# A layer with attention and eight experts: the experts' first bias carried by a constant factor in the gathered rows, and the first stage rearranged

## The diff under test

A normalised row sums to zero, so its first feature is minus the sum of the others. The change leaves that feature out of the transposed row and puts a constant 1.0 in its place after the other 127. The weights for it are built on the chip in a new step: the first feature's row of weights is subtracted from the other 127 rows, the bias takes the 128th, and the result is stored to device memory and loaded from there by the expert tiles. The value half gets 1 added as well. The bias matmul of the value half, the bias operand of the gate half's activation, and the gate biases in the second weights' rows go. The dense branch's last bias (`b2`) moves from a matmul in every `ff_down` into the experts' second bias. In the first stage the statistics are taken batch by batch, and other work is moved: the split of the second weights, two resets, the second half's choice, the undoing of the second norm. A few matmuls whose results are not used are put into TensorE's stream (`stay_warm`).

```diff
-    RX, ..., DT = 5
+    DT = 4
+    XC, IC, WC = 1, D + 1, D + 2
+    ewf = nc.dram_tensor("expert_first", (NE, P, H2), F32).ap()
...
+            def load_fold(e):                                    # SyncE
+                q = e % 2
+                free_wait(sp, fold_out[q], 16 * (e // 2))
+                sp.dma_start(fold_rows[q], ew1[e]).then_inc(fold_in[q], 16)
+                sp.dma_start(fold_base[q][0:P - 1, :], ew0[e:e + 1, :].broadcast_to([P - 1, H2])).then_inc(fold_in[q], 16)
...
+            for e in range(NE):
+                sp.wait_ge(s("folded"), e + 1)
+                sp.dma_start(ewf[e], fold_rows[e % 2]).then_inc(fold_out[e % 2], 16)
+                if e + 2 < NE:
+                    load_fold(e + 2)
...
-                sp.dma_start(ew_ring[:, u, :], ew1[bass.ds(e, 1)]...
+                sp.dma_start(ew_ring[:, u, :], ewf[bass.ds(e, 1)]...
-                sp.dma_start(w2_ring[:, u, :], ew2g[bass.ds(e, 1)]...
+                sp.dma_start(w2_ring[:, u, :], ew2[bass.ds(e, 1)]...
...
+            def second_rows(i):                                  # GpSimd
+                cs = ROUTES[i][1]
+                bs = slice(i * NBATCH // 2, (i + 1) * NBATCH // 2)
+                g.iota(ids[:, bs, :], ..., base=TOKENS + i * NBATCH // 2 * SEQ, channel_multiplier=TPB)...
+                g.tensor_copy(xn_rows[:, cs, WC], top[:, 8, cs]).then_inc(s("second_rows"), 1)
+                pool.wait_ge(s("second_rows"), 2 * i + 2)
...
                 if k == 1:
-                    g.memset(br_ring[:, :, :], 0.0).then_inc(s("c_ring"), 1)
-                    for q in range(4):
-                        pool.wait_ge(list_dma[q], list_count(q, NT))
-                    g.iota(ids, ...)
-                    g.tensor_copy(xn_rows[:, :, D + 1], top[:, 8, :]).then_inc(s("second_rows"), 1)
                 for c in range(NT):
+                    if k == 1 and c % HALF == 0:
+                        second_rows(c // HALF)
...
             def swish(n):                                        # ScalarE
-                for f in range(2):
-                    last = a.activation(sg[:, n % 2, f * MT:(f + 1) * MT], banks[:, 2 + n % 2, f * MT:(f + 1) * MT],
-                                        ACT.Gelu_apprx_sigmoid, bias=w2_ring[:, n % RW, 2 * D + f:2 * D + f + 1])
-                last.then_inc(s("sg_ready"), 1)
+                a.activation(sg[:, n % 2, :], banks[:, 2 + n % 2, :], ACT.Gelu_apprx_sigmoid).then_inc(s("sg_ready"), 1)
...
-            norm_batches(0, 1)                                   # VectorE
-            norm_batches(1, 2)
+            for t_ in range(TPB):
+                stat(0, t_)
+            moments_of(0)
...
-            norm_batches(2, 3)
-            apply_batch(1)
-            fold_cols()
-            norm_batches(3, 5)
-            fold_parts()
-            apply_batch(2)
-            norm_batches(5, 7)
-            for b in (3, 4):
-                apply_batch(b)
-            norm_batches(7, 8)
-            for b in (5, 6, 7):
-                apply_batch(b)
+            moments_of(2)
+            fold_cols()
+            apply_batch(1)
+            fold_parts()
+            for b in range(3, NBATCH):
+                moments_of(b)
+                apply_batch(b - 1)
+            apply_batch(NBATCH - 1)
...
-            split_weights()
-            for i in range(2):
-                v.memset(reset[i], 1.0).then_inc(s("reset_set"), 1)
+            undo_second_norm()
+            split_weight(0)
             dve.wait_ge(s("gates_ready"), NBATCH // 2)
-            first_best(0)
+            best(0, gates[:, ROUTES[0][1], :])
+            count(0)
+            mask_first(0)
             gate_gap(0)
             for h in range(2):
                 split_a(0, h)
-            slots(0, 0)
+            slots(0, 3)
             gate_weights(0)
-            dve.wait_ge(s("gates_ready"), NBATCH)
-            first_best(1)
-            gate_gap(1)
             feature_q(0, 0)
             feature_k(0, 0)
-            slots(1, 7)
             feature_q(0, 1)
             feature_k(0, 1)
-            gate_weights(1)
+            dve.wait_ge(s("gates_ready"), NBATCH)
+            best(1, gates[:, ROUTES[1][1], :])
...
+            def fold(e):
+                q = e % 2
+                dve.wait_ge(fold_in[q], 32 * (e // 2 + 1))
+                v.tensor_tensor(fold_rows[q], fold_rows[q], fold_base[q], ALU.subtract).then_inc(s("folded"), 1)
...
             def dve_step(b, ff, att, proj, more, split):
                 if att:
                     mask_kv(b + 1)
+                for e in range(2 * (b + 1), min(2 * (b + 1) + 2, NE)):
+                    fold(e)
+                if b == -1:
+                    count(1)
+                    mask_first(1)
...
+            rest = {-1: rest_of_first, 0: second_best, ...}      # rest_of_first: split_weight(1), slots(1, 7), gate_gap(1)
...
+            def stay_warm(place, n):                             # TensorE
+                for _ in range(n):
+                    mm(place, ident[:, :], ident[:, :], start=True, stop=True)
...
             def ff_down(b, h, fs=range(NF)):
-                if 0 in fs:
-                    mm(banks[:, bank, :], ones_b[:, 0:P], bias_2[:, :, :].rearrange("p c n -> p (c n)"),
-                       start=True, stop=False)
...
-            rank(0, 0)
+            rank(0, 3)
             pe.wait_ge(s("gates_ready"), NBATCH - 1)
             project_q(0, 0)
-            project_q(0, 1)
             pe.wait_ge(s("slots_ready"), 1)
             project_kv(0, 0)
+            project_q(0, 1)
...
             def rows_up(n):
-                if n == 0:
-                    pe.wait_ge(s("kf_ready"), QN - 1)
+                if n < 2:
+                    pe.wait_ge(s("qf_ready"), QN - 1 + n)
+                if n == 1:
+                    pe.wait_ge(s("res_done"), 2 * MID)
...
                 for f in range(2):                               # expert_up, the value half
                     for i, (w_, x_) in enumerate(PARTS):
-                        mm(banks[:, 4 + n % 2, f * MT:(f + 1) * MT], w1_split[:, n % RS, w_, FE + f * P:FE + (f + 1) * P],
-                           xT_p[:, n % RT, x_, :], start=(i == 0), stop=False)
-                    last = mm(banks[:, 4 + n % 2, f * MT:(f + 1) * MT], br_ring[:, u, f * P:(f + 1) * P],
-                              ones_b[:, :], start=False, stop=True)
+                        last = mm(banks[:, 4 + n % 2, f * MT:(f + 1) * MT],
+                                  w1_split[:, n % RS, w_, FE + f * P:FE + (f + 1) * P], xT_p[:, n % RT, x_, :],
+                                  start=(i == 0), stop=(i == 2))
```

More of the change, by code:

```diff
@@ L128, in layer_kernel @@
         first_b = sb("first_b", [P, NE], BF16)
-        reset = [wqkv_raw[:, i * NT * NE // 4:(i + 1) * NT * NE // 4].bitcast(BF16) for i in range(2)]
-        reset.append(sb("reset", [P, NE * NT], BF16)[:, :])
+        reset_all = sb("reset_all", [P, NE * NT], BF16)
         num = sb("num", [P, NE])
@@ L166, in layer_kernel @@
         tile_s = masked[:, :, :].rearrange("p c e -> p (c e)")[:, 0:4 * NM].rearrange("p (a j) -> p a j", a=4)
-        er_rows = flat_ring[:, 3 * ROWB:3 * ROWB + ROWB // 2].bitcast(BF16)
+        er_rows = er_all[:, 3 * D:7 * D // 2].bitcast(BF16)
+        fold_rows = [ew_ring[:, 2 * q, :] for q in range(2)]
+        fold_base = [ew_ring[:, 2 * q + 1, :] for q in range(2)]
         with nc.sbuf_tensor("aT_all", [P, NT * P], F32) as aT_all:
@@ L200, in layer_kernel @@
         ring_in = [s(f"ring_in_{u}") for u in range(RW)]
+        fold_in, fold_out = ew_in[0:2], ring_in[0:2]
+        FOLD_IN, FOLD_OUT = 32 * (NE // 2), 16 * (NE // 2)
         list_dma = [s(f"list_dma_{q}") for q in range(4)]
         back_dma = [s(f"back_dma_{q}") for q in range(4)]
-        y_in = [[s(f"y_in_{k}_{b}") for b in range(NBATCH)] for k in range(2)]
+        BY_DMA = (3, 4, 5)
+        y_in = [[s(f"y_in_{0 if b in BY_DMA else k}_{b}") for b in range(NBATCH)] for k in range(2)]
         a_t = (bb, x1)
@@ L283, in _ @@
             sp.wait_ge(s("tile_x_ready"), 2)
+            for q in range(2):
+                sp.wait_ge(fold_out[q], FOLD_OUT)
             def load_weights(n, e):
@@ L431, in rows_norm @@
                 last.then_inc(s("xn_pool"), 1)
+            g.iota(first_b[:, :], pattern=[[CAP // P, NE]], base=0, channel_multiplier=0,
+                   allow_small_or_imprecise_dtypes=True).then_inc(s("c_first"), 1)
+            resets = ((reset_all[:, :], NT), (reset_half, NT // 2))
+            for rows, n in resets:
+                g.memset(rows, 1.0).then_inc(s("c_reset"), 1)
+            pool.wait_ge(s("c_reset"), 2)
+            for rows, n in resets:
+                g.memset(rows.rearrange("p (e c) -> p e c", c=n)[:, :, 0:1], 0.0).then_inc(s("c_reset"), 1)
             for b in range(NBATCH):
                 roots(b)
-            g.iota(first_b[:, :], pattern=[[CAP // P, NE]], base=0, channel_multiplier=0,
```

(114 more changed lines are left out.)

160 lines of the change are left out of this document (83 added, 77 removed).

## What the kernel has to compute

```python
xn = layernorm(x)                                  # mean 0 over the 128 features of a token
# attention branch: a = layernorm(xn)*g1+be1; q, k, v = a @ qkv_w + qkv_b; linear attention with elu+1;
#   y = xn + attention @ out_w + out_b; y + gelu(layernorm(y)*g2+be2 @ w1 + b1) @ w2 + b2
gate = xn @ gate_w                                 # 8 experts
weights, sel = top_k(gate, 2); weights = softmax(weights)
h = einsum('ecd,td->tec', dense_1_w, xn) + dense_1_b      # c: 512 columns, gate and value interleaved
g, v = clip(h[..., 0::2], None, 9), clip(h[..., 1::2], -9, 9)
h = g * sigmoid(1.702 * g) * (v + 1)
y = einsum('edf,tef->ted', dense_2_w, h) + dense_2_b
out = x + attention_branch + sum over the two chosen experts of weight * y
```

## Where the time went without the edit

| what | value |
|---|---|
| time, median of 3 | 510.47 us (509.87 to 512.44) |
| profiled execution | 508.22 us, span 506.2 us |
| busy share: TensorE, VectorE, ScalarE, GpSimd | 91%, 77%, 66%, 67% |
| TensorE busy, 230 to 300 us (experts) | 69.98 of 70 us, granted clock 1.00 |
| TensorE busy, 40 to 60 and 60 to 80 us | 15.18 (granted clock 0.84) and 14.40 of 20 us |
| TensorE busy, 220 to 230 us | 7.69 of 10 us, granted clock 0.66 |
| longest wait of the experts' first transposes, for gathered rows | 4.6 us |
| row scatter on GpSimd, 128 indirect DMAs | 966 ns median each, from 49.1 to 217.6 us |
| of these the last of the first list and the first of the second | chain of waits: a DMA from 131.20 us, the next scatter at 134.47 us |
| result scatter on GpSimd, 142 indirect DMAs | 981 ns shortest, 1486 ns longest |

### Its profile

The page is one execution under the profiler, slowest core; times in us unless marked ns, Lnnn a source line. Parts: engine busy times, 40 slices in busy tenths (PEclk is TensorE's granted clock), DMA queues, the critical chain, the costliest instruction groups (busy, mean ns, idle before and its releaser), DMA issues.

```text
span 506.2 us, 11732 instructions
## 1 busy us (share of the span) xinstructions
PE 461.1 (91%) x3576; PEld 423.4 (84%) x3592; DVE 391.4 (77%) x1003; ACT 333.7 (66%) x761; POOL 339.7 (67%) x335
## 2 busy tenths in 40 slices
PE   2689569899899999959999999999999999999987
PEld 2588458778788898859999999999999999887976
DVE  6989688886969786677777777777787778359885
ACT  2587959595756556676767777777777777646332
POOL 8698777777777777715787878778778677702100
PEclk9999799999999999979999999999999999999999
DMA  8400111111141121535777676868687876077952
GB/s 276 132 3 2 53 55 53 50 55 53 45 134 54 53 74 56 159 102 154 217 223 225 200 236 185 249 203 250 183 254 206 242 210 213 18 277 187 231 221 83
DMA packets 47191, 74.42 MB, mean 147 GB/s; under 512 B 9197, under 2 KB 29561, under 8 KB 47130
## 3 DMA queue, kind: packets, MB, share of 16 engines
q1 hardware_dynamic: 37626, 53.47, 34.6%
q0 software_dynamic: 9504, 20.21, 13.1%
HBM read 51.17 MB, written 23.39 MB: 147 GB/s over the span
## 4 chain that ended last, share of the span: by engine, by line
PE 55%; POOL 23%; issue 9%; DVE 6%; DMA 5%; ACT 1%; POOLq 0%; DVEq 0%; SPq 0%; ACTq 0%
POOL expert_rows L446 23%; PE banks L1498 13%; PE banks L1474 11%; PE banks L1484 10%; DMA expert_rows<-xn_rows,slot_u 4%; PE banks L1362 4%; PE banks L1486 4%; PE banks L1461 3%; PE banks L1234 2%; PE banks L1345 2%; DVE stats L729 2%; PE banks L1500 2%; PE banks L1224 1%; PE banks L1298 1%; PE banks L1313 1%
## 5 line engine op out<-in xcount | busy, mean ns | idle before, releaser
L446 POOL DMA_INDIRECT expert_rows<-xn_rows,slot_u x128 | 128.3, 1002 | 40.8 <-issue 38.4
L1498 PE MATMUL banks<-w_ring,hs 128*128 128x128 f32 x568 | 82.9, 282 | 0.5 <-DVE hs L1183 0.5
L1152 DVE TENSOR_TENSOR w_split<-ew_ring,w_split 128x512 fp32r<-128x512 f32 x71 | 49.1, 692 | 39.4 <-ACT w_split L636 35.2
L477 POOL DMA_INDIRECT expert_out<-bb,xg_first x48 | 56.7, 1181 | 30.3 <-ACT bb L677 13.6
L1498 PEld LDWEIGHTS banks<-w_ring,hs 128*128 128x128 f32 x568 | 75.4, 193 | 1.6 <-DVE hs L1183 0.7
L1484 PE MATMUL banks<-xT_p,w_split 128*128 128x256 f32 x426 | 71.6, 297 | 0.0
L1474 PE MATMUL banks<-xT_p,w_split 128*128 128x256 f32 x426 | 68.9, 298 | 0.6 <-DVE xT_p L1170 0.5
L477 POOL DMA_INDIRECT expert_out<-bb,x x46 | 54.4, 1182 | 14.7 <-issue 12.2
L477 POOL DMA_INDIRECT expert_out<-bb,ek x48 | 53.3, 1110 | 16.2 <-issue 11.9
L1484 PEld LDWEIGHTS banks<-xT_p,w_split 128*128 128x128 f32 x426 | 61.7, 194 | 0.0
L666 ACT ACTIVATE ysb<-banks,w_ring 128x256 f32<-128x256 f32 x142 | 60.0, 484 | 1.3 <-PE banks L1474 1.2
(11 more groups left out here) (217 smaller groups left out, 908.1 us busy)
## 6 DMA issues: line engine op xcount, KB each, us to landing
ew_ring<-in_ew SPq DMA_DIRECT2D x71, 256.0 KB
w_ring<-in_ew2g SPq DMA_DIRECT2D x71, 129.0 KB
x_all<-in_src SPq DMA_DIRECT2D x8, 512.0 KB, 4.3
out<-x_all SPq DMA_DIRECT2D x7, 512.0 KB, 4.3
xg_first<-expert_rows SPq DMA_DIRECT2D x24, 132.0 KB
ek<-expert_rows SPq DMA_DIRECT2D x24, 132.0 KB
x_all<-expert_out POOLq DMA_DIRECT2D x6, 512.0 KB, 9.0
x<-expert_rows SPq DMA_DIRECT2D x23, 132.0 KB
```

What stands on the lines that cost most here:

```text
L446: g.indirect_dma_start(xs, bass.IndirectOffsetOnAxis(ap=index, axis=0), src, None)\
L477: g.indirect_dma_start(ye, bass.IndirectOffsetOnAxis(ap=xg[n % RX][:, t, D:D + 1].bitcast(U32), axis=0), yo[:, n % RY, t, :], None, bounds ...
L1152: v.tensor_tensor(w1_split[:, n % RS, 1, :], ew_ring[:, n % RW, :], w1_split[:, n % RS, 0, :], ALU.subtract).then_inc(s("w1_low"), 1)
L1498: mm(banks[:, 6 + n % 2, t * D:(t + 1) * D], hs[:, n % 2, c * MT + t * P:c * MT + (t + 1) * P], w2_ring[:, u, c * D:(c + 1) * D], start=(c ...
```

## On the chip

New time over old: 0.9904, so faster.

| what | before | changed kernel |
|---|---|---|
| time, median | 510.55 us (4 runs) | 505.6 us (4 runs, 505.13 to 506.35) |
| ratio to the kernel before | | 0.9904, 95% interval 0.9878 to 0.993 |
| profiled execution, span | 508.22, 506.2 us | 505.63, 503.8 us |
| busy: TensorE, VectorE, ScalarE, GpSimd | 91, 77, 66, 67% | 89, 78, 62, 65% |
| start to the first expert matmul | 223.56 us | 231.96 us (+8.4) |

What follows compares the result with a forecast made beforehand. It took TensorE, with GpSimd as full, to bound the expert stage, and the row scatter the front. Gains of 9 + 7 + 1.5 = 17.5 us gave about 493 us, between 483 and 503.

Steps and rivals of the forecast that it cites:

- Expert stage: Expert tiles: without two bias matmuls a tile, 9 of a possible 17 us gained, about 2.84 us a tile.
- the 17 us: Expert stage on TensorE: the full gain over 71 tiles if each needs 2.72 us instead of 2.96 us.
- That limit: Expert stage on GpSimd: two result scatters of 0.98 and 1.36 us, 0.30 us ahead of each, fill 2.94 us a tile.
- The front: Everything before the experts: 7 us gained in all, with the row scatter as the chain of waits.
- eight VectorE operations: Attention before the experts: what the folds add on VectorE, set against the front's gains; no separate time given.
- What the prediction feared of the fold: Part of the strongest way to a slower kernel, about 514 us: VectorE's folds take back the first stage's gain; slower 0.03.
- The earlier start of the row scatter: First stage: feeding TensorE batch by batch and dropping work ahead of the first choice gives an estimated 5 us.
- The drain of the row scatter between the two lists: Row scatter before the experts: the drain between its lists goes, some 2 us.
- The end: End of the kernel: 1.5 us gained from the last batches' bias products and the looser sums.
- the ten bias products taken out of the attention: Attention on TensorE: ten bias products of 512 columns go, at twice 0.12 us each about 2.4 us.
- the warming matmuls put in: Before the experts on TensorE: they add some 3 us, thought to fall in idle time.

## Review

### Why the prediction was wrong

The measured time is 505.6 us, 12.6 us above the predicted 493 us. The prediction added up 9 us from the expert stage, 7 us from all that runs before it (the front) and 1.5 us from the end. The terms, one by one:

1. **Expert stage, predicted -9 us, measured -9.9 us.** Right in size, for a wrong reason, so by luck. Two bias products of 256 columns fewer a tile do save 0.25 us (2.96 to 2.71 us a tile). The prediction then took 8 of the 17 us away because GpSimd's two result scatters fill 2.94 us of a tile, and counted on 2.84 us a tile. That limit did not hold: the longer scatter, 1.36 us before, came down to 1.12 us, and most tiles follow at 2.71 us. What was lost instead is in long tiles, among them every eighth, when SyncE loads the numbers of eight tiles into registers and issues no DMA for 2.7 us, so that the next weights come late. With four at a time, and the broadcast row split as in point 2, the stage fell by 3 us, from 205.7 to 202.6 us; the rest of the loss is open.

2. **The front, predicted -7 us, measured +8.4 us. This is the step that failed**, and it makes up more than the whole difference. The prediction counted the fold (the new step that subtracts the first feature's row of weights from the other 127) as eight VectorE operations, and put its DMAs at nothing without a reason. The main cause of the measured outcome is one of them: the load that copies the first feature's row to 127 partitions in a single DMA, eight times. It took 13.8 us for 254 KB, and the row scatter's DMAs beside it landed late (median 3.3 instead of 2.3 us, 13.5 us of waits on GpSimd instead of 2.1), so the experts started at 231.96 instead of 223.56 us. Split into 112 and 15 partitions, with the same bytes and nothing else changed, the experts start at 224.0 us and the kernel takes 500.03 us, 0.9816 of the time before instead of 0.9904. With 127 different rows in the same shape it stays slow (510.74 us, one run). So of the 15.4 us by which the front missed, this load made 8.0; the other 7.4 us were gains that were not there to be had (points 4 and 5). The Trainium skill says, in DMA: Bandwidth & Descriptors, section Why a DMA increments its semaphore by 16 and not by 1, that a DMA runs on the largest number of engines up to 16 that divides the slowest dimension of both its sides, and that 127 partitions give 1. The trace agrees, though its records do not name the engine: the load of 127 ends in a single share, its packets go one at a time, and while it runs alone SyncE's queue takes 5.6% of the time of the 16 engines, of which one engine would be 6.25%; the loads of 112 and 15 partitions end in 16 and 15 shares.

3. **What the prediction feared of the fold, that it delays the attention, happened but did not count.** VectorE waited 16.9 us for fold loads and the attention ended 8 us late. With that wait removed and the loads kept, the attention ended 11.6 us sooner and TensorE then waited 17.4 us for the gathered rows; the time was 507.61 us (one run). The scatter is the chain that ended last. Had only the scatter been on time, the attention would have held the experts instead: its end at 225.2 us and 1.8 us from the experts' first transposes to their first matmul make about 227.0 us, an estimate from these rows that no run tried, against 224.0 us with the split load, which put both right.

4. **The earlier start of the row scatter, predicted 5 us, measured 0.2 us** (49.06 to 48.84 us). TensorE did finish the gates 1.9 us sooner, but VectorE's choice of experts for the first half of the tokens started at 39.72 instead of 39.78 us. VectorE needs about 3.48 us a batch for statistics and normalisation, GpSimd's powers follow one batch at a time behind it, and the last of them ended at 36.98 instead of 35.40 us. I had read TensorE as what sets that stage, since the chain of waits ran through it; VectorE was as full. No run changed this stage alone.

5. **The drain of the row scatter between the two lists, predicted 2 us, measured 1.6 us** (3.27 to 1.65 us from the last scatter of the first list to the first of the second), but the scatter's whole length did not shrink as much: with the broadcast row in two loads it was 169.0 us from the first to the last issue, against 167.6 us before, and with no fold at all 166.5 us. There the experts start at 222.2 us, so the front could give some 1.3 us, not 7, and only where the fold cost nothing.

6. **The end, predicted -1.5 us, measured -0.9 us.** What of it made the 0.9 us was not tried. Ahead of the experts, the ten bias products taken out of the attention (2.4 us by the prediction) and the warming matmuls put in (3 us by the prediction, in idle time, a figure that no row shows) cannot have counted for much, because TensorE waits for the gathered rows at the end of that stage in any case: 5.0 us in the changed kernel, 6.3 us with the broadcast row in two loads. No run takes either out alone.

### What to carry to other kernels

A small DMA off the critical path is not free because its bytes are few: ask over how many partitions it is cut, and what else is in flight while it runs. Here a row for 127 partitions was cheap as 112 and 15 and dear as one DMA, so try the shape before blaming bandwidth. When two chains are late by the same amount, take each away alone: removing the more visible wait, on VectorE, bought nothing. And before a unit that looks full is counted as a limit, check whether its operations are at their shortest: GpSimd's longer scatter was at 1.36 us where the shortest takes 0.98 us.

### What the runs showed of the hardware

A DMA of 127 partitions of 2 KB took 13.8 us, its packets one at a time, and made others late on both queues: the load that needs a store of 256 KB, issued 0.3 us after such a DMA, went out 14.5 us after that store, where it was 3.6 us behind loads of 112 and 15 partitions. Fifteen of the store's sixteen shares had ended 8 us before the last. GpSimd's indirect DMAs took up to 6.0 us to land in the changed kernel instead of 4.8 us, and 3.3 instead of 2.3 us in the median.

An indirect DMA of 128 rows on GpSimd takes 0.98 us at its shortest in the expert stage, and up to 1.49 us; the mean there fell from 1.16 to 1.07 us (164.4 and 152.1 us busy for 142) when TensorE's tile became shorter. It is no fixed cost, and what stretches it was not tried.

TensorE's clock followed its idle time. Where TensorE stood for 17.4 us ahead of the experts, the granted clock over 220 to 240 us was 0.56, against 0.83 in the changed kernel, where it stood for 5.0 us; both are means over stretches at its two levels, 1.2 and 2.4 GHz. The experts' first six matmuls, which follow this wait, take 1.62 us in every run here, where those of later tiles take 0.95 us.
